# Spread matmuls in row halves of the array, with the order of all calls laid out anew

## What was changed

`score` writes its rows in another order: position first, then half of the heads. So all the rows of one position parity lie in one half of the partitions. `spread_probs` contracts only these 64 rows (32 of high parts and 32 of low ones) in the upper or the lower half of the array. The high and low copies of the probabilities go in pieces of 32 rows. The constant `spread` is half as wide; GpSimd makes a pattern of 32 columns, and ScalarE widens it to 16 copies of each. The order of the calls is new on all four engines, in the lists of the first blocks and in the period.

```diff
-        spread = sb("spread", [P, L, P], f32r)
+        spread = sb("spread", [P, LP, P], f32r)
+        sel = sb("sel", [P, LP * HH])
...
             def constants_spread():
-                sp_f = rows(r_sb[:, :, :])
-                link(nc.gpsimd.memset(sp_f, 0.0))
-                v = sp_f.rearrange("p (a b h d) -> p a b h d", a=LP, b=2, h=HH)
-                for ih in range(KH):
-                    for b in range(2):
-                        link(nc.gpsimd.affine_select(out=v[:, :, b, :, :], in_=v[:, :, b, :, :],
-                                                     compare_op=ALU.not_equal, fill=1.0,
-                                                     base=-(64 * ih + 32 * b), channel_multiplier=1,
-                                                     pattern=[[-HH, LP], [-1, HH], [0, DH]]))
+                link(nc.gpsimd.memset(sel[:, :], 0.0))
+                for quadrant in range(4):
+                    link(nc.gpsimd.affine_select(out=sel[:, :], in_=sel[:, :], compare_op=ALU.not_equal, fill=1.0,
+                                                 base=-32 * quadrant, channel_multiplier=1, pattern=[[-1, 32]]))
...
             def probs_high(blk):
...
                 for ih in range(KH):
-                    rows = slice(64 * ih, 64 * ih + 64)
-                    last = nc.scalar.copy(pr[ih][rows, :], s_sb[rows, :, :].rearrange("p m n -> p (m n)"))
+                    for li in range(2):
+                        mine = slice(64 * li + 32 * ih, 64 * li + 32 * ih + 32)
+                        last = nc.scalar.copy(pr[ih][mine, :], s_sb[mine, :, :].rearrange("p m n -> p (m n)"))
...
             def spread_in():
                 act.wait_ge(const_step, CONST_ALL)
-                nc.scalar.copy(spread[:, :, :].rearrange("p a b -> p (a b)"),
-                               rows(r_sb[:, :, :])).then_inc(spread_ready, 1)
+                nc.scalar.copy(spread[:, :, :].rearrange("p a (h d) -> p (a h) d", d=DH),
+                               sel[:, :].unsqueeze(2).to_broadcast([P, LP * HH, DH])).then_inc(spread_ready, 1)
...
             def probs_low(blk):
                 dve.wait_ge(probs_hi, nth(blk, 1, 1))
                 for ih in range(KH):
-                    rows = slice(64 * ih, 64 * ih + 64)
-                    last = nc.vector.tensor_tensor(pr[ih][64 - 64 * ih:128 - 64 * ih, :],
-                                                   s_sb[rows, :, :].rearrange("p m n -> p (m n)"),
-                                                   pr[ih][rows, :].bitcast(f32), ALU.subtract)
+                    for li in range(2):
+                        mine = slice(64 * li + 32 * ih, 64 * li + 32 * ih + 32)
+                        other = slice(64 * li + 32 - 32 * ih, 64 * li + 64 - 32 * ih)
+                        last = nc.vector.tensor_tensor(pr[ih][other, :],
+                                                       s_sb[mine, :, :].rearrange("p m n -> p (m n)"),
+                                                       pr[ih][mine, :].bitcast(f32), ALU.subtract)
...
             def score(blk, lp):
...
-                        row = 64 * ih + 32 * li
+                        row = 64 * li + 32 * ih
...
             def spread_probs(blk, t):
...
                 for li in range(2):
-                    last = nc.tensor.matmul(ps[:, li, :], spread[:, 2 * lp + li, :], pr[ih][:, :],
+                    half = slice(64 * li, 64 * li + 64)
+                    last = nc.tensor.matmul(ps[:, li, :], spread[half, lp, :], pr[ih][half, :],
                                             start=True, stop=True)
```

```diff
...
                 if b + 1 < B:
                     spread_probs(b + 1, 4)
+                    spread_probs(b + 1, 5)
                 if b < B:
                     down(b, 1)
                     up(b, 4)
-                if b + 1 < B:
-                    spread_probs(b + 1, 5)
-                if b < B:
                     up(b, 5)
                     down(b, 2)
-                    down(b, 3)
-                if b + 1 < B:
-                    spread_probs(b + 1, 6)
-                if b < B:
                     up(b, 6)
                     up(b, 7)
+                if b + 1 < B:
+                    spread_probs(b + 1, 6)
+                    spread_probs(b + 1, 7)
+                if b < B:
+                    down(b, 3)
+                    up(b, 8)
+                    up(b, 9)
...
                     up(b, 17)
                     down(b, 13)
-                if b + 1 < B:
-                    up(b + 1, 0)
-                if b < B:
                     down(b, 14)
                     down(b, 15)
                 if b + 1 < B:
+                    up(b + 1, 0)
                     up(b + 1, 1)
+                    weights_transpose(b + 1)
                 if b + 2 < B:
                     spread_probs(b + 2, 0)
-                if b + 1 < B:
-                    weights_transpose(b + 1)
                 if b < B:
                     down(b, 16)
```

More of the change, by code:

```diff
@@ L496, in period @@
                     root_of_sum(b + 1)
+                if b + 3 < B:
+                    gather(b + 3)
                 if b + 2 < B:
@@ L510, in _ @@
             rstd_of(0, 0)
+            constants_spread()
             gather_first(1)
             bias_in(0)
-            constants_spread()
+            rstd_of(0, 1)
             sum_of(0, 0)
-            rstd_of(0, 1)
             sum_of(0, 2)
@@ L523, in _ @@
             sum_of(1, 1)
-            sum_of(1, 2)
             bias_in(1)
             rstd_of(0, 2)
+            sum_of(1, 2)
             sum_of(1, 4)
@@ L663, in period @@
                     square(b, 9)
+                    square(b, 10)
+                if b + 1 < B:
+                    normalise(1, b + 1)
                 if b + 2 < B:
                     qkv_out(b + 2, 0)
-                if b < B:
-                    square(b, 10)
-                if b + 2 < B:
                     qkv_out(b + 2, 1)
                 if b + 1 < B:
-                    normalise(1, b + 1)
+                    transposed_hi(1, b + 1)
                 if b < B:
                     square(b, 11)
-                if b + 1 < B:
-                    transposed_hi(1, b + 1)
+                    square(b, 12)
                 if b + 2 < B:
@@ L706, in _ @@
             weight_hi(2)
+            normalise(0, 0)
             weight_hi(3)
             weight_hi(4)
-            normalise(0, 0)
             weight_hi(5)
@@ L717, in _ @@
             qkv_out(0, 2)
+            spread_in()
             qkv_out(0, 3)
@@ L720, in _ @@
             weight_hi(9)
-            spread_in()
             qkv_out(0, 5)
             weight_hi(10)
+            weight_hi(11)
+            weight_hi(12)
             exponent(0)
-            weight_hi(11)
             probs_high(0)
@@ L741, in _ @@
             exponent(1)
+            square(0, 0)
+            square(0, 1)
+            probs_high(1)
+            weights_out(0)
             qkv_out(1, 5)
[L743 to L746, removed]
             square(0, 2)
@@ L749, in _ @@
             square(0, 4)
-            attention_hi(1, 0)
+            normalise(0, 2)
             square(0, 5)
-            normalise(0, 2)
             square(0, 6)
@@ L756, in _ @@
             qkv_out(2, 0)
+            attention_hi(1, 0)
             attention_hi(1, 1)
@@ L760, in _ @@
             qkv_out(2, 2)
+            qkv_out(2, 3)
             square(0, 8)
-            qkv_out(2, 3)
+            qkv_out(2, 4)
             square(0, 9)
-            qkv_out(2, 4)
+            square(0, 10)
             normalise(1, 1)
             transposed_hi(1, 1)
-            square(0, 10)
             logits_out(1)
+            router(1)
             square(0, 11)
-            router(1)
             square(0, 12)
             square(0, 13)
+            qkv_out(2, 5)
+            exponent(2)
             square(0, 14)
-            exponent(2)
             square(0, 15)
+            probs_high(2)
+            weights_out(1)
             square(0, 16)
-            qkv_out(2, 5)
-            probs_high(2)
             square(0, 17)
             square(1, 0)
-            weights_out(1)
             square(1, 1)
@@ L1007, in period @@
             def period(b):
+                if b > 0:
+                    add_experts(b - 1)
+                if b < B:
+                    hidden_lo(b, 1)
+                if b + 1 < B:
+                    weighted_values(b + 1, 2)
+                    weighted_values(b + 1, 3)
                 if b + 2 < B:
                     norm_stats(0, b + 2)
-                if b > 0:
-                    add_experts(b - 1)
-                if b + 1 < B:
-                    weighted_values(b + 1, 2)
                 if b < B:
-                    hidden_lo(b, 1)
                     weigh(b, 2)
-                if b + 1 < B:
-                    weighted_values(b + 1, 3)
-                if b < B:
                     weigh(b, 3)
@@ L1024, in period @@
                     hidden_lo(b, 2)
```

(226 more changed lines are left out.)

77 lines of the change are left out of this document (17 added, 60 removed).

## What the kernel has to compute

```python
h = jnp.take(table, x, axis=0)                     # (8, 1024, 256)
# attention over the 8 positions, 16 heads of 16, per column n
qkv = einsum('lne,fe->lnf', layernorm(h), qkv_proj) + qkv_bias
attn = softmax(SCALE * einsum('bld,bmd->blm', q, k), axis=-1)
o = einsum('blm,bmd->bld', attn, v)
h = h + einsum('lni,ei->lne', o, out_proj) + out_bias
# experts
flat = layernorm(h).reshape(-1, 256)
scores = sigmoid(flat @ Wg.T)
topk_idx, topk_w = route(scores, bias_corr)        # 4 of 16 experts, two of four groups
y = einsum('eti,ehi->eth', relu(einsum('th,eih->eti', flat, W1))**2, W2)
h = h + einsum('eth,te->th', y, cw) + relu(flat @ Ws1.T)**2 @ Ws2.T
```

## The kernel as it stood

| what | value |
|---|---|
| median of three runs | 1239.5 us |
| span of the profiled execution | 1240.1 us |
| TensorE matmul busy | 1198.8 us (97%) |
| TensorE weight load busy | 1012.1 us (82%) |
| VectorE busy | 1028.3 us (83%) |
| ScalarE busy | 593.5 us (48%) |
| GpSimd busy | 505.2 us (41%) |
| chain of work that ended last | TensorE 91%, VectorE 6% |
| TensorE busy in the first 40, the next 40 and the 40 us after | 19.7, 30.9 and 35.8 us |
| longest wait of TensorE | 15.2 us, for the first normalised rows |

### Its profile

How to read it: one execution, slowest core, us unless ns; L and a number is a source line. 1 busy time by engine, 2 the same in 40 slices (tenths; PEclk the granted TensorE clock), 3 DMA queues, 4 the chain that set the end, 5 groups by cost and what they waited for, 6 DMA issues and landing times.

```text
span 1240.1 us, 19788 instructions
## 1 busy us (share of the span) xinstructions
PE 1198.8 (97%) x7428; PEld 1012.1 (82%) x7428; DVE 1028.3 (83%) x1750; ACT 593.5 (48%) x1054; POOL 505.2 (41%) x699
## 2 busy tenths in 40 slices
PE   4698999999999999999999999999999999999998
PEld 3367788787888878788887879888788887978897
DVE  6999888997979789797988979798897879888643
ACT  4234545444554554445454444645454454444443
POOL 7437345152633516363351635425163541506000
PEclk9799999999999999999999999999999999999999
DMA  6002222031222203122221322212132221202131
GB/s 226 1 18 86 69 70 86 19 119 52 86 86 68 87 19 120 51 87 71 67 87 33 104 68 87 68 60 79 52 103 69 83 72 41 98 35 97 59 110 62
DMA packets 34127, 91.64 MB, mean 74 GB/s; under 512 B 4720, under 2 KB 13296, under 8 KB 34032
## 3 DMA queue, kind: packets, MB, share of 16 engines
q1 hardware_dynamic: 30960, 81.99, 19.7%
q0 software_dynamic: 3072, 8.39, 2.2%
HBM read 81.46 MB, written 8.91 MB: 73 GB/s over the span
## 4 chain that ended last, share of the span: by engine, by line
PE 91%; DVE 6%; issue 1%; POOL 1%; ACT 1%; DMA 0%; POOLq 0%; DVEq 0%; SPq 0%
PE psY L1349 33%; PE psH L1334 32%; PE psB L1384 10%; PE psB L1400 4%; PE psA L1431 4%; PE psA L1419 2%; PE psB L1419 2%; DVE ring L293 1%; PE psA L1443 1%; PE psB L1368 1%; PE psA L1368 1%; DVE ring L873 1%; DVE w_lo L794 1%; PE psA L1457 1%; PE psA L1450 0%
## 5 line engine op out<-in xcount | busy, mean ns | idle before, releaser
L1349 PE MATMUL psY<-w_hi,hid_hi 128*128 128x256 f32 x1152 | 326.8, 284 | 1.0 <-DVE hid_lo L810 1.0
L1349 PE MATMUL psY<-w_hi,hid_lo 128*128 128x256 f32 x1152 | 324.3, 282 | 0.0
L1349 PE MATMUL psY<-w_lo,hid_hi 128*128 128x256 f32 x1152 | 324.0, 281 | 0.0
L557 ACT ACTIVATE p_sb<-r_sb 128x512 f32<-128x512 f32 x288 | 180.9, 628 | 263.8 <-DVE r_sb L804 218.8
L559 ACT ACTIVATE hid_hi<-r_sb 128x512 fp32r<-128x512 f32 x288 | 179.4, 623 | 207.7 <-PE psY L1349 205.1
L804 DVE SCALAR_TENSOR_TENSOR r_sb<-psH,cwB 128x512 f32<-128x512 f32 x256 | 173.1, 682 | 80.4 <-PE psH L1334 77.6
L1349 PEld LDWEIGHTS psY<-w_hi,hid_hi 128*128 128x128 f32 x1152 | 217.6, 189 | 21.7 <-DVE hid_lo L810 12.5
L1334 PE MATMUL psH<-xT_hi,w_hi 128*128 128x512 f32 x576 | 230.1, 399 | 0.5 <-ACT r_sb L552 0.5
L1334 PE MATMUL psH<-xT_hi,w_lo 128*128 128x512 f32 x576 | 227.5, 395 | 0.0
L1334 PE MATMUL psH<-xT_lo,w_hi 128*128 128x512 f32 x576 | 226.9, 394 | 0.0
L1349 PEld LDWEIGHTS psY<-w_lo,hid_hi 128*128 128x128 f32 x1152 | 217.4, 189 | 9.3
(11 more groups left out here) (152 smaller groups left out, 1847.5 us busy)
## 6 DMA issues: line engine op xcount, KB each, us to landing
cwB<-cw_dram SPq DMA_DIRECT2D x128, 512.0 KB, 3.7
out<-h SPq DMA_DIRECT2D x32, 256.0 KB, 3.2
xin<-table,idx POOLq DMA_INDIRECT x64, 3.3
ring<-w_t SPq DMA_DIRECT2D x4, 256.0 KB, 4.7
h<-w_t SPq DMA_DIRECT2D x2, 512.0 KB, 8.6
ring<-w_t SPq DMA_DIRECT2D x1, 512.0 KB, 4.8
p_sb<-w_t SPq DMA_DIRECT2D x2, 256.0 KB, 8.0
cwB<-w_t SPq DMA_DIRECT2D x1, 512.0 KB, 8.6
```

Of the source, the lines that this page charges most:

```text
L557: nc.scalar.activation(p_sb[:, n % 2, :], r_sb[:, n % 2, :], ACT.Square)
L1349: last = nc.tensor.matmul(psY[:, j // 2, (j % 2) * D:(j % 2 + 1) * D], hid[a][:, e % R, j * P:(j + 1) * P], W2[b][:, e, :], start=(e == 0 ...
```

## On the chip

Change in run time: +0.31%.

The kernel after takes 1243.46 us (median of five runs, 1242.65 to 1245.37) against 1239.5 us before (1238.7 to 1239.83): a ratio of 1.0031, 95% interval 1.0020 to 1.0041. It is 2.5 to 5.1 us slower.

The account below looks back on a forecast made before the run. The prediction took TensorE to bound the kernel in steady state. From 1239.5 us before, a gain of 9.4 us in 16 blocks, less 2 us charged for the longer probability chain, led to 1232 us, between 1217 and 1247.

Parts of the forecast that it names:

- TensorE sets the pace in mid-run: Steady state: TensorE is busy for all 70 us of a stretch, VectorE 60; shortening TensorE's stream shortens the kernel equally.
- The two halves can run side by side: Spread calls: two 64-row matmuls overlap in array halves, saving at most 0.23 us a call, 29 us for 128 calls.
- A visit costs 0.25 us: Array's change to row halves for spread calls: 0.25 us for each visit, five visits a block.
- forecast gain of 0.59 us a block: Spread calls: three pairs at 0.71 us instead of 0.92, two singles at 0.48 instead of 0.46; 9.4 us in 16 blocks.
- The longer chain of probabilities costs 2 us in the first blocks: From scores to spread: four VectorE operations instead of two; 2 us charged for first blocks and where the order is tight.
- The new order can win or lose only at the start and in the tail: Order of calls: reordering alone can win only in the first 120 us and the tail; no separate size given.

## Afterwards

### Why the prediction was wrong

The main cause of the outcome: the row halves do make the spread matmuls overlap, but each change of the array's shape costs as much as that brings. A block's eight spread calls win 0.228 us each, 1.82 us in all. The array goes to row halves and back five times a block, called a visit here, and each visit loses 0.365 us, the same 1.82 us. The prediction forecast 1232 us; the kernel took 1243.46 us, 3.96 us more than before, and the traces differ in the first 180 us alone.

- **TensorE sets the pace in mid-run.** This held. TensorE is busy in all of the 70 us from 580 to 650 us, before and after. With every spread call issued twice, and nothing else changed, the time from one block to the next (the period) rose by 1.89 us, and the kernel took 1271.78 us.
- **The two halves can run side by side.** This held. A further spread call within a visit costs 0.237 us in halves, and a call costs 0.465 us in full shape, a factor of 1.96. The Trainium skill, TensorEngine Tiling (Array Packing), section Theoretical Speedup, gives up to 2 for a dimension of 64 at most; the trace agrees for calls within a visit.
- **A visit costs 0.25 us.** This is the step that failed: the price of a change of shape, beside the matmuls, was too low. It is 0.365 us by the period: with the row halves alone undone in the new order the period stayed at 73.14 us, so the 1.82 us that eight overlapping calls win are all spent in five visits. Compared matmul by matmul around the visits, it is 0.38 us. The forecast gain of 0.59 us a block, 9.4 us in the run, came out at zero. The estimate was read from the score matmuls, which use the array in column quarters, from the last full matmul to the first one behind them, which gave 0.21 us. Part of the cost lies behind that point: the first full matmul after a visit holds the array for 0.23 us where its like takes 0.12. The trace of before shows the same 0.23 us behind its score matmuls, from 1109.24 to 1109.47 us. That is 0.11 us more, and 0.21 + 0.11 = 0.32 us would have left 0.24 of the 0.59 us a block. The weight loader's rows fit this: normally one matmul ahead, it starts together with its own matmul at each change of shape. That this is the whole of the price no run shows.
- **The longer chain of probabilities costs 2 us in the first blocks.** The size was about right. The low parts of the probabilities, which VectorE makes ahead of the spread, take four operations instead of two, 2.77 us instead of 1.39. The first spread call waits 1.65 us longer than with the row halves undone, and the experts of the second block start 1.67 us later. Undoing the halves in the new order gave 1241.57 us, 1.9 us less than with them.
- **The new order can win or lose only at the start and in the tail.** In mid-run it neither won nor lost, with a period of 73.127 us in the old order and 73.139 us in the new one, both with full spread matmuls. It does not win at the start either: the kernel with the new order and without row halves is 0.2 to 2.6 us slower than before (ratio 1.0002 to 1.0021). Which of its moved calls costs this was not isolated. In the old order the row halves would have been far worse, 1279.06 us, since the four low parts then reach the first spread call too late in every block; the new order is what hides the doubled chain.

So of the 4 us about 1.9 go with the row halves, by their longer chain at the start, and some 1.8 with the new lists of calls and the new way to the constant, by the medians of 1243.46, 1241.57 and 1239.77 us (the last is the kernel before, timed beside the second). This split is not firm, since the granted clock in the first 110 us moves the time as well. Two runs of the kernel before with a mean granted clock of 0.991 took 1242.45 and 1242.63 us, and the kernel after took 1243.04 and 1242.65 us at 0.991. None of the five runs of the kernel after had a mean above 0.992, while ten of thirteen runs of the kernel before had 0.994 to 0.997. Whether the change lowers the clock, and how much of the 4 us comes that way, stays open.

### What to carry to other kernels

Work in a smaller tile shape pays by the visit: with 0.228 us won for each pair of overlapping matmuls and 0.365 us lost for each change there and back, one pair alone lost 0.14 us here and two together won 0.09 us. By these prices a longer row of pairs would win more, which no run here tried. To read such a cost from a trace, measure from the last matmul of the old shape to the second one after the return, because the first one back carries part of it; or issue the work twice within a visit, which separates the price of the work from that of the visit. And an engine that shows 100% busy by modelled durations can still hide lost time, so compare the distance of the starts with that of undisturbed neighbours.

### What was not expected

- The period was 73.139 us with the halves and without them. That is chance as far as the runs tell: the five visits lost 0.08 us a block more than the overlap won, and the matmuls away from them were faster by as much.
- Splitting an operation on 64 rows into two of 32 saves nothing on each: 0.682 us instead of 0.686 on VectorE, 0.618 as before on ScalarE.
- The start of the kernel before varied by 1.9 us between two traces, while its period agreed to 0.001 us. In the earlier of them the granted clock of TensorE was 0.83 from 100 to 110 us (0.50, the 1.2 GHz level, from 102 to 105 us), in the other 1.00 there, and that is where the earlier one fell behind.
